# Up products with the weights stationary, no second transposes, and static index columns in two expert stages

### What is the reference?

```python
def _L0_cond_ref(x, t_emb, router_W, router_bias, w1, w3, w2, W1e, W2e):   # D 256, HE 256, E 8, K 2
    shared = jax.nn.silu(xf @ w1) * (xf @ w3) @ w2
    ...
    h = jax.nn.gelu(jnp.einsum('nc,ech->enh', xf, W1e), approximate=False)
    y = jnp.einsum('enh,ehc->enc', h, W2e)
    routed = jnp.einsum('ne,enc->nc', combine, y)
    return ((shared + routed) / (N_SHARED + K)).reshape(Bb, Tt, C)
def _L0_ffn_ref(x, Wr, br, W1, b1, W2, b2):                                # H 256, D 512, E 8, K 2
    ...
    h = jax.nn.relu(jnp.einsum('bsh,ehd->bsed', x, W1) + b1)
    y = jnp.einsum('bsed,edh->bseh', h, W2) + b2
    return jnp.einsum('bseh,bse->bsh', y, cw)
...
x = x + _L0_ffn_ref(_L0_cond_ref(x, cond_1024, ...), ...)
x = x + _L1_ffn_ref(_L1_cond_ref(x, cond_1024, L1_cond_weight), ...)
```

### What was edited?

The up product takes a 128 x 128 piece of the expert's weights as the stationary operand and the 128 tokens of the tile as the moving one, so it gives the hidden values already transposed, and `pose_h` goes. The bias of the second stage then lies along partitions: ScalarE adds it and does the Relu, a piece of 128 at a time, and `b1_all` is loaded in that form, without the broadcast; VectorE makes the high part there. In the first stage ScalarE's order is `x_high`, `h_high`, `gelu`. GpSimd's loop is written out for all 72 tiles and takes its index columns directly, so VectorE's copies of them and SyncE's passing on of completions go; VectorE waits for a scatter's end itself. SyncE's list of steps has a lag of 0 in the first stage, so the loads in `side_sync` stand ahead of its first tile.

```diff
@@ -39,11 +39,11 @@
         self.t, self.slot, self.turn, self.place = t, slot, turn, place
-def pipeline(eng, tiles, work, unroll=UNROLL, slots=None, before_loop=None):
...
+    lag = max(stage for stage, _ in work) + warm
...
@@ -54,8 +54,10 @@
                           (s >= lag, s - stage)))
     for s in range(lag):
+        if before_loop and s == lag - warm:
+            before_loop()
         step(s)
-    if before_loop:
+    if before_loop and not warm:
         before_loop()
...
@@ -370,51 +366,38 @@
                         if not ffn:
                             side["pool"](pool)
-                        def gather(c):
-                            pool.wait_ge(gidx_ready, c.t + 1)
-                            pool.wait_ge(x_posed, c.t + 1)
+                        def gather(t):
+                            if t >= UNROLL:
+                                pool.wait_ge(x_posed, t + 1)
                             pool.sem_inc(pool_passed, 1)
                             pool.indirect_dma_start(
-                                out=xg[:, c.slot, :], out_offset=None, in_=src,
-                                in_offset=bass.IndirectOffsetOnAxis(ap=gi[:, c.slot, :], axis=0),
-                            ).then_inc(x_in[c.slot], 16)
-                        def scatter(c):
-                            pool.wait_ge(sidx_ready, c.t + 1)
-                            pool.wait_ge(y_done, ready(c.t))
+                                out=xg[:, t % UNROLL, :], out_offset=None, in_=src,
+                                in_offset=bass.IndirectOffsetOnAxis(ap=gather_idx[:, t:t + 1], axis=0),
+                            ).then_inc(x_in[t % UNROLL], 16)
+                        def scatter(t):
+                            pool.wait_ge(y_done, ready(t))
                             pool.sem_inc(pool_passed, 1)
                             pool.indirect_dma_start(
-                                out=dst, out_offset=bass.IndirectOffsetOnAxis(ap=si[:, c.slot, :], axis=0),
-                                in_=yo[:, c.slot, :], in_offset=None).then_inc(y_out[c.slot], 16)
-                        pipeline(pool, SLOT_TILES, ([(0, gather)] if ffn else []) + [(8, scatter)])
+                                out=dst, out_offset=bass.IndirectOffsetOnAxis(ap=scatter_idx[:, t:t + 1], axis=0),
+                                in_=yo[:, t % UNROLL, :], in_offset=None).then_inc(y_out[t % UNROLL], 16)
+                        for s in range(SLOT_TILES + 8):
+                            if ffn and s < SLOT_TILES:
+                                gather(s)
+                            if s >= 8:
+                                scatter(s - 8)
                         for u in range(UNROLL):
                             pool.wait_ge(y_out[u], 16 * (SLOT_TILES // UNROLL))
-                    @block.sync
-                    def _(sp):
-                        def gather_end(c):
-                            sp.wait_ge(x_in[c.slot], (c.turn + 1) * 16)
-                            sp.sem_inc(gathered, 1)
-                        def scatter_end(c):
-                            sp.wait_ge(y_out[c.slot], (c.turn + 1) * 16)
-                            sp.sem_inc(scattered, 1)
-                        def load(c):
-                            sp.wait_ge(x_posed, free(c.t))
-                            sp.dma_start(xg[:, c.slot, :], src[bass.ds(c.t * P, P), :]).then_inc(x_in[c.slot], 16)
-                        sp.sem_inc(scattered, UNROLL)
-                        if ffn:
-                            sp.sem_inc(gathered, UNROLL)
-                            pipeline(sp, SLOT_TILES, [(0, gather_end), (8, scatter_end)])
-                        else:
-                            pipeline(sp, SLOT_TILES, [(0, load), (8, scatter_end)],
-                                     before_loop=lambda: side["sync"](sp))
+                    if not ffn:
+                        @block.sync
+                        def _(sp):
+                            def load(c):
+                                sp.wait_ge(x_posed, free(c.t))
+                                sp.dma_start(xg[:, c.slot, :], src[bass.ds(c.t * P, P), :]).then_inc(x_in[c.slot], 16)
+                            pipeline(sp, SLOT_TILES, [(0, load)], before_loop=lambda: side["sync"](sp))
...
@@ -443,23 +423,17 @@
                             b = c.slot % 2
                             e = expert_of(c)
                             pe.wait_ge(xlo_done, ready(c.t))
-                            for kc in range(KC):
-                                wh = up_hi[:, bass.ds(e, 1), kc, :].rearrange("p o n -> p (o n)")
-                                wl = up_lo[:, bass.ds(e, 1), kc, :].rearrange("p o n -> p (o n)")
-                                MM(up_ps[b], xb_hi[:, b, kc, :], wh, start=(kc == 0), stop=False)
-                                MM(up_ps[b], xb_lo[:, b, kc, :], wh, start=False, stop=False)
-                                last = MM(up_ps[b], xb_hi[:, b, kc, :], wl, start=False, stop=(kc == KC - 1))
+                            pe.wait_ge(act_done, free(c.t))
+                            for hc in range(HC):
+                                o = up_ps[b][:, hc * P:(hc + 1) * P]
+                                cols = slice(hc * P, (hc + 1) * P)
+                                for kc in range(KC):
+                                    wh = up_hi[:, bass.ds(e, 1), kc, cols].rearrange("p o n -> p (o n)")
+                                    wl = up_lo[:, bass.ds(e, 1), kc, cols].rearrange("p o n -> p (o n)")
+                                    MM(o, wh, xb_hi[:, b, kc, :], start=(kc == 0), stop=False)
+                                    MM(o, wh, xb_lo[:, b, kc, :], start=False, stop=False)
+                                    last = MM(o, wl, xb_hi[:, b, kc, :], start=False, stop=(kc == KC - 1))
                             last.then_inc(up_done, 1)
-                        def pose_h(c):
-                            b = c.slot % 2
-                            pe.wait_ge(act_done, ready(c.t))
-                            for hc in range(HC):
-                                last = TR(hT_ps[b][:, hc * P:(hc + 1) * P],
-                                          hs[:, b, hc * P:(hc + 1) * P], ident)
-                            last.then_inc(h_posed, 1)
                         def down(c):
                             b = c.slot % 2
@@ -474,7 +448,7 @@
                                 last = MM(y_ps[b], hb_hi[:, b, hc, :], wl, start=False, stop=(hc == HC - 1))
                             last.then_inc(down_done, 1)
-                        pipeline(pe, SLOT_TILES, [(3, pose_x), (4, up), (5, pose_h), (6, down)],
+                        pipeline(pe, SLOT_TILES, [(3, pose_x), (4, up), (6, down)],
                                  unroll=2 * UNROLL, slots=UNROLL,
                                  before_loop=side and (lambda: side["tensor"](pe)))
...
@@ -489,24 +463,35 @@
                         def gelu(c):
                             b = c.slot % 2
                             act.wait_ge(up_done, ready(c.t))
-                            act.wait_ge(h_posed, free(c.t))
+                            act.wait_ge(hlo_done, free(c.t))
                             nc.scalar.activation(hs[:, b, :], up_ps[b], ACT.Gelu).then_inc(act_done, 1)
+                        def relu(c):
+                            b = c.slot % 2
+                            e = load_expert(mybir.EngineType.Activation, c.t)
+                            act.wait_ge(up_done, ready(c.t))
+                            act.wait_ge(hlo_done, free(c.t))
+                            for hc in range(HC):
+                                cols = slice(hc * P, (hc + 1) * P)
+                                last = nc.scalar.activation(
+                                    hs[:, b, cols], up_ps[b][:, cols], ACT.Relu,
+                                    bias=b1_all[:, bass.ds(e, 1), hc:hc + 1].rearrange("p o n -> p (o n)"))
+                            last.then_inc(act_done, 1)
                         def h_high(c):
                             b = c.slot % 2
-                            act.wait_ge(h_posed, ready(c.t))
+                            act.wait_ge(act_done, ready(c.t))
                             act.wait_ge(down_done, free(c.t))
-                            nc.scalar.activation(flat(hb_hi, b), hT_ps[b],
-                                                 ACT.Relu if ffn else ACT.Copy).then_inc(hhi_done, 1)
+                            nc.scalar.activation(flat(hb_hi, b), hs[:, b, :], ACT.Copy).then_inc(hhi_done, 1)
                         act.sem_inc(x_posed, UNROLL)
-                        for s in (up_done, h_posed, down_done):
+                        for s in (up_done, down_done):
                             act.sem_inc(s, 2)
                         if side:
                             side["small"](act)
                             act.wait_ge(x_in[UNROLL - 1], 16)
                             side["loads"](act)
```

(59 more changed lines are left out.)

### What did one profiled run look like?

The page is one execution under the profiler, slowest core; times in us unless marked ns, Lnnn a source line. Parts: engine busy times, 40 slices in busy tenths (PEclk is TensorE's granted clock), DMA queues, the critical chain, the costliest instruction groups (busy, mean ns, idle before and its releaser), DMA issues. The chain is left out here.

```text
span 951.1 us, 21917 instructions
## 1 busy us (share of the span) xinstructions
PE 726.8 (76%) x5344; PEld 534.8 (56%) x5345; DVE 657.6 (69%) x1519; ACT 382.4 (40%) x884; POOL 441.5 (46%) x468
## 2 busy tenths in 40 slices
PE   5599999748999990441149999999998167777787
PEld 1245566526777780331127777777776056666666
DVE  2787777725656662569856677777775489999995
ACT  4543343324555451442003232232322166666665
POOL 0037777703444453349454566566564333333330
PEclk9799999959999995555559999999999589999999
DMA  7975666455444433991002222222221333333321
GB/s 259 410 287 198 239 206 227 167 178 199 132 132 128 130 118 107 294 290 42 0 21 64 83 77 83 83 77 80 80 83 61 117 101 104 111 115 108 106 87 45
DMA packets 76383, 129.09 MB, mean 136 GB/s; under 512 B 12928, under 2 KB 59712, under 8 KB 74432
## 3 DMA queue, kind: packets, MB, share of 16 engines
q1 hardware_dynamic: 59776, 81.18, 25.9%
q0 software_dynamic: 16000, 45.11, 14.2%
q10 hardware_dynamic: 576, 2.43, 0.7%
HBM read 79.31 MB, written 49.35 MB: 135 GB/s over the span
## 5 line engine op out<-in xcount | busy, mean ns | idle before, releaser
L387 POOL DMA_INDIRECT cond_experts_out<-cond_yo,cond_si x72 | 69.7, 969 | 93.2 <-DVE cond_yo L560 91.4
L378 POOL DMA_INDIRECT ffn_xg<-cond_out,ffn_gi x72 | 69.7, 968 | 78.4 <-DVE ffn_gi L520 74.8
L1335 PE MATMUL bank<-V_q,u_hi 128*128 128x256 f16 x256 | 64.1, 292 | 36.2 <-DVE u_lo L1450 36.2
L732 POOL DMA_INDIRECT cond_slots_in<-xrow,row_idx x64 | 71.8, 1122 | 36.0 <-POOL row_idx L727 26.2
L387 POOL DMA_INDIRECT ffn_experts_out<-ffn_yo,ffn_si x72 | 71.1, 987 | 32.8 <-issue 19.5
L499 ACT ACTIVATE ffn_hb_hi<-bank 128x512 f16<-128x512 f32 x72 | 43.0, 597 | 95.3 <-PE bank L460 91.2
L472 PE MATMUL bank<-W2f_hi,ffn_hb_hi 128*128 x288 | 78.5, 273 | 0.5 <-DVE ffn_yo L557 0.5
L474 PE MATMUL bank<-W2f_lo,ffn_hb_hi 128*128 x288 | 78.5, 273 | 0.0
L473 PE MATMUL bank<-W2f_hi,ffn_hb_lo 128*128 x288 | 78.5, 273 | 0.0
L537 DVE TENSOR_TENSOR ffn_hs<-bank,b_all 128x512 f32<-128x512 f32 x72 | 49.8, 692 | 38.1 <-PE bank L452 38.1
L487 ACT ACTIVATE ffn_xb_hi<-bank 128x256 f16<-128x256 f32 x72 | 27.6, 384 | 118.6 <-PE bank L438 118.6
(11 more groups left out here) (246 smaller groups left out, 2308.1 us busy)
## 6 DMA issues: line engine op xcount, KB each, us to landing
stage<-in_wexp SPq DMA_DIRECT2D x8, 1536.0 KB
cond_slots_in<-ys SPq DMA_DIRECT2D x18, 512.0 KB, 10.0
cond_xg<-cond_slots_in SPq DMA_DIRECT2D x72, 128.0 KB, 2.1
y<-cond_experts_out POOLq DMA_DIRECT2D x32, 256.0 KB, 4.6
z<-ffn_experts_out SPq DMA_DIRECT2D x64, 128.0 KB, 2.1
hidden<-in_xT SPq DMA_DIRECT2D x8, 512.0 KB, 6.1
xrow<-in_x SPq DMA_DIRECT2D x32, 128.0 KB, 2.4
shared_out<-ys SPq DMA_DIRECT2D x32, 128.0 KB, 1.7
```

Of the source, the lines that this page charges most:

```text
L378: pool.indirect_dma_start(out=xg[:, c.slot, :], out_offset=None, in_=src, in_offset=bass.IndirectOffsetOnAxis(ap=gi[:, c.slot, :], axis=0) ...
L387: pool.indirect_dma_start(out=dst, out_offset=bass.IndirectOffsetOnAxis(ap=si[:, c.slot, :], axis=0), in_=yo[:, c.slot, :], in_offset=None ...
L732: pool.indirect_dma_start(out=xs_d, out_offset=bass.IndirectOffsetOnAxis(ap=row_idx[:, u, k:k + 1], axis=0), in_=xrow[:, u, :], in_offset= ...
L1335: MM(down_ps[b], u_hi[:, pr, fc, tok], V2_q[:, fc, :], start=(fc == 0), stop=False)
```

### How fast was the old version?

| what | value |
|---|---|
| median of 3 runs | 955.42 us (953.63 to 955.57) |
| the profiled execution, its span | 951.1 us |
| TensorE products (PE) busy | 726.8 us |
| TensorE weight loads (PEld) busy | 534.8 us |
| VectorE (DVE) busy | 657.6 us |
| ScalarE (ACT) busy | 382.4 us |
| GpSimd (POOL) busy | 441.5 us |

### What did the forecast say?

The prediction took TensorE to bound the second stage; about 26 us saved there and 9 us in the first, less a start perhaps 4 us later, partly given back, made about 30 us less: 925 us, range 904 to 952.

### Did it help?

Change in run time: +8.1%.

The changed kernel takes 1031.96 us (median of 4 runs, 1028.61 to 1036.48) against 954.97 us before: a ratio of 1.081 (95% interval 1.078 to 1.084), 77 us slower. The forecast was 30 us faster.

A forecast was written before the change was run, and what follows sets the result against it.

The forecast's parts named there:

- The bound: Second expert stage before the change: TensorE busy through all of 200 us, 3.27 us a tile; VectorE, GpSimd and ScalarE have room.
- room: First stage: products and transposes explain about 1.75 of 2.0 us a tile; the rest, short gaps, absorbs part of the saving.
- The size of a 128-column product: Up products: six of 0.21 us become 24 of an estimated 0.054 to 0.06, if the weight load stays hidden.
- The forecast of 2.9 us a tile: Second stage after the change: 0.44 us of transposes lost, up to 0.15 gained, about 0.36 saved a tile.
- the sequencer's sum: Second-stage tile: 24 register addresses at 46 ns, 1.1 us, plus 38 pairs at 0.03, 1.1 us; 2.2 under 2.9.
- the risk: TensorE's sequencer, second stage: 24 register addresses a tile, not 12; fits in all, but up products alone run close.
- The rival that the prediction called strongest: Weight load not hidden: 0.084 us a 128-column pair, tiles grow 0.28 and 0.14 us, 985 us; chance one in seven.
- The other part of the change: ScalarE's Relu pieces and GpSimd's 2 us a tile stay under 2.9; shorter bias load and dropped index copies give some back.
- the later start of the first stage: Synchronous queue issues biases and constants before the first tile: start perhaps 4 us later, some of it given back.

### Why was the prediction wrong?

The main cause of the 77 us is TensorE's sequencer, which forms weight addresses between the weight loads. With the weights stationary in 128 x 128 pieces, a tile of the second stage needs 16 weight addresses formed from the expert's register for its up products, not 4, and a tile of the first 8, not 4. From the start of such an operation to the start of the load that needs it 96 ns pass (61 in its short form), while products of 128 columns can follow each other every 56 ns. So a group of three products takes 0.249 us in the second stage instead of 0.168. With half of these addresses fixed (the low parts read expert 0's weights) and nothing else changed the kernel took 932.6 us, with all of them fixed 905.7, against 1032.0 with them. With the same expert's weights for every tile and these operations kept it took 1014.6, so it is the operations and not the data (the register loads lost address operations of their own there, and 13 of the 17 us less lie in the gap at these loads).

- The bound: the prediction said that TensorE's array held the second stage before. That was right (busy for 200 of 200 us). What it hid is that the sequencer had a lead there: under products of 256 and 512 columns, 0.11 and 0.22 us apart, an address of 96 ns is covered. A hint stood in the first stage before, where the up products have 256 columns: 22.3 us of gaps ahead of its up and down products (14.9 and 7.4), which the prediction took for room.
- The size of a 128-column product, forecast at 0.054 to 0.06 us, was right where no address is formed: 0.056 with all of them fixed, with TensorE full at 2.86 us a tile. The forecast of 2.9 us a tile was that of a kernel without the address operations.
- The failed step is the sequencer's sum. The prediction named the risk, priced an address at its recorded 46 ns, added pairs at 0.03 us, and set the total of 2.2 us against a tile of 2.9 as if the sequencer could spread it over the tile; so the risk got no term in the sum and no chance of its own. An address costs 96 ns from its start to the load that needs it. And the sum must be held against the array group by group: two addresses and three loads are 0.25 us, three products 0.168. Even at the prediction's own prices the 16 addresses and 24 pairs of the up products come to 1.46 us, over the 1.30 to 1.44 that it gave the array for them.
- A second loss was not in the sum: without a lead, the waits, the register load of the expert (0.30 us) and the first address of `up` and of `down` are no longer covered, and gaps open ahead of both steps. That they close with fixed addresses is shown; which of these three fills how much of them is not. The table adds up the distances of the starts on TensorE over both stages, in us. The up products cost 67 us more and the gaps 55, the second transposes give 47 back; with 1 us less elsewhere that makes 73 of the 77. With the addresses fixed, 62 us come back in the products and 65 in the gaps. The profile puts 15.0 us of the gaps ahead of the down products down to VectorE's results (1.2 before); with all addresses fixed it is 1.3 again, so that too follows from the address operations.

| kernel | up products | second transposes | gaps ahead of up | gaps ahead of down |
|---|---|---|---|---|
| before | 143.0 | 47.2 | 15.1 | 7.8 |
| changed | 209.7 | none | 36.4 | 41.5 |
| changed, addresses of the low parts fixed | 148.9 | none | 26.8 | 12.5 |
| changed, all up addresses fixed | 147.5 | none | 10.5 | 2.8 |
| changed, one expert for all tiles, operations kept | 206.9 | none | 23.3 | 40.1 |

- The rival that the prediction called strongest, a weight load not covered by 128 columns, had nearly the right price by luck (0.084 us a product; 0.083 measured) and the wrong cause: with the addresses fixed the same loads vanish under the products. Its 985 us were 47 too few, as the gaps had no term there either.
- The Trainium skill's page "TensorE: Matmul & The Clock Gate" (Back-to-back issue gap) gives about 81 ns for sustained 128-column pairs. This case measures 83 ns with addresses from registers, and 56 without. So here load and product alone take less than the page's figure, and the measurement decides.
- The other part of the change was small, as forecast, but a loss: with the up part put back alone the kernel took 960.0 us, 0.6% over the one before. The prediction put the later start of the first stage at perhaps 4 us; on TensorE it is 5.3 us in the changed kernel.

### What carries over to other kernels?

Count the addresses that come from a register for each product, and not only the columns: turning the stationary and the moving operand around can keep the columns and multiply the addresses. Price a sequencer operation by the distance from its start to the start of what needs it, and compare sequencer and array over each short group of products, since a total over the tile hides a group that cannot be fed. An array that is busy all the time does not show how near the sequencer is.

### What did the runs show of the hardware that was not expected?

Behind an address operation recorded with 46 ns the load that needs it starts 96 ns after the operation's start; behind one recorded with 32 ns, 61. TensorE takes loads and products of 128 columns in float16 every 56 ns when no address comes from a register, so there a load of 128 x 128 is fully covered by 128 columns. Halving the address operations of the up products brought 99 of 126 us: with one address for three products the group took 0.168 us, the same as with none, and with two 0.249. The cost is not in proportion to the count; what shows is the longer of the sequencer's and the array's time for a group.
